# Attention in sixteen units of 256 queries with three score banks, and an end stage in chunks of 4, 4, 4, 2 and 2 tiles

## The chip, the cores and the metric

The kernel runs on one core of one Trainium2 chip. The metric is the device time of one execution in microseconds; three runs gave 979.51, 980.12 and 981.47 us, median 980.12 us. Beside them one execution was profiled, and every row below comes from it.

## The reference, cut to what matters

The input is `x` (2048 x 256, float32) and a sparse 0/1 matrix `adj` (2048 x 2048). A graph layer is added to `x`, then a transformer block with a routed feed-forward part. The change touches the attention of the block and what follows it up to the routing:

```python
h = _layernorm(x, ln1_g, ln1_b)
q, k, v = h @ wq + bq, h @ wk + bk, h @ wv + bv      # 8 heads of 32 columns
attn = softmax(q @ k.T / sqrt(32))                   # per head, 2048 x 2048
x = x + concat(attn @ v) @ wo + bo
h2 = _layernorm(x, ln2_g, ln2_b)
probs = softmax(h2 @ router_w + router_b)            # 8 experts
_, topk_idx = top_k(probs, 2)                        # later experts overwrite earlier ones
for i in range(8):                                   # the first 410 tokens that chose expert i
    out = out.at[sel].set(gelu(xi @ w1[i] + b1[i]) @ w2[i] + b2[i])
return x + out
```

## The kernel before

Five engines run their own lists of instructions, written out in program order; semaphores connect them. TensorE (PE) multiplies, VectorE (DVE) and ScalarE (ACT) read its results from eight accumulator banks of 128 x 512 float32, GpSimd (POOL) works on the main on-chip memory, SyncE (SP) issues most transfers. The stages follow each other: the graph layer (0 to some 240 us), projections, attention, routing, experts (from 810.9 us). A tile is 128 rows of the 2048; there are sixteen.

**Attention before** has eight units: four heads (one of two groups `g`) times 512 queries (`QC`, one of four columns `c`). A unit has 64 steps, one for each of 16 key tiles `kt` and four heads `h`. What a unit does:

- Row maxima (`make_max`, L801): with q and k in half precision, two heads' scores of 128 queries against 512 keys go into two neighbouring banks (`wide`), in two matmuls that use different rows of the array; DVE takes the maximum (`read_max`, L1446). 32 such items and two transposes of the result ("row", L807), which ACT copies into an extra row of the stacked q (`place_max`, L1134), make the 34 slots of a ring over the two wide buffers. They belong to the unit after; unit 0's are made ahead of the attention.
- Scores (`scores`, L817): per step one matmul, 97 rows deep (three stacked parts of 32 and the row with the maximum), 128 keys by 512 queries into bank 4 or 5 in turn. ACT takes the exponential from there into `PT` (L1192), which holds 4 key tiles of 4 x 512 columns. A score matmul waits for the exponential of two steps earlier.
- Values (`weigh`, L826): 16 times a unit, four float32 matmuls with 32 weight columns each, one head in each quarter of the array's columns, into bank 6. The trace shows each of them as two instructions, eight in a group.
- Denominators (`sum_rows`, L832): the same form with a matrix of ones into bank 7. PE does it for 5 of the 16 key tiles; the other 11 are first added up by POOL (L590, ten additions of 2048 columns), and one group takes their sum (`sum_p`).
- The end of a unit: ACT copies bank 6 out (`save_ctx`, L1158), DVE inverts bank 7 in place, 128 columns at a time, and multiplies (L1462, L1464).

Which step each piece stands at is given by tables of numbers (`RING_STEPS`, `PV_STEPS`, `ONES_STEPS`, `SUM_STEP`, `DIVIDE_STEPS`); pieces of a unit at steps past 63 stand in the unit after.

**The end stage** takes the sixteen tiles in four chunks of four (`TC`): output projection (`make_wo`, L861), addition and statistics on DVE (`sum_x2`, L1486, L1248), the inverse deviation on POOL (L536), normalisation (`norm_x2`, L1260), transposes (`turn_h2`, L872), copies on ACT that apply the gain and bias (`keep_h2`, L1152), router logits (`make_logits`, L881), ranking on DVE (`rank`), a count of places on PE (`make_pos`), slots (`give_slots`), and the scatter of the rows by POOL (`scatter`, L616). Chunks 0 to 2 stand between the steps of unit 7, the last chunk behind it: `start_last_wo` (L900), `make_end` (L906). Gain and bias on the rows that are scattered are applied separately, by POOL (L604, L607) or DVE (L1502, L1505). The first expert matmul (L985) needs the scattered rows of all chunks back from memory, transposed and split.

The exponential's order and waits on ACT, in the kernel before:

```python
act.wait_ge(s_mm, m + 1)
...
act.wait_ge(pv_done, k0 + 1)
...
A(PT[:, kt % PTK, h * QC:(h + 1) * QC], B[4 + m % 2], ACT.Exp, scale=SCALE)
```

## Time and profile before

| what | value |
|---|---|
| median of three runs | 980.12 us |
| the profiled execution, its own time | 980.06 us |
| its span, first to last instruction | 978.3 us |
| busy PE / DVE / ACT / POOL | 868.6 / 696.5 / 605.7 / 483.1 us |
| first exponential of unit 0, unit 1, unit 7 | 303.4, 362.3, 684.8 us |
| last exponential starts | 769.7 us |
| first expert matmul (L985) | 810.9 us |

A line of the profile names the source line, engine and operation, the tile written and the tiles read, the shape, how often it ran, its busy time and the mean duration of one, then the engine's idle time ahead of it and what ended most of it. A matmul's duration contains its way through the array, so the distance between the starts of two instructions tells more than their lengths. "PEld" is the loading of weights into the array.

### The profile page before, as it was taken

How to read it: one execution, taken by the hardware profiler on the slowest of the kernel's cores; microseconds unless marked ns; L12 is line 12 of the kernel's file. 1: busy time of each engine (PE TensorE's matmuls, PEld its weight loads, DVE VectorE, ACT ScalarE, POOL GpSimd, SP SyncE). 2: the span in 40 equal slices, each digit the busy share in tenths (PEclk: the TensorE clock that was granted, in tenths of full speed). 3: DMA queues.
4: the chain of work that ended last, by engine and by line, in shares of the span. 5: the costliest groups of instructions: out<-in, count | busy, mean ns of one | idle time of the engine just before them, and what ended most of it. 6: DMA issues, size and time to landing. Idle time of an engine off the chain costs nothing.

```text
span 978.3 us, 15224 instructions
## 1 busy us (share of the span) xinstructions
PE 868.6 (89%) x5624; PEld 412.3 (42%) x5624; DVE 696.5 (71%) x1259; ACT 605.7 (62%) x1106; POOL 483.1 (49%) x259
## 2 busy tenths in 40 slices
PE   2989999998897999999999999999698729899995
PEld 1858888886442222222222222222343325455552
DVE  6747888898588677778778778777644455566662
ACT  2467888885335767676767777676444406677671
POOL 1001222222233797979697988979556047122112
PEclk9999999999987999999999999999978958999998
DMA  8803348000505000000002000000000215854400
GB/s 296 238 5 133 124 143 221 1 2 9 122 1 129 1 1 1 1 1 1 1 1 86 1 1 1 1 1 1 1 0 30 101 56 180 305 188 147 140 27 33
DMA packets 53052, 66.83 MB, mean 68 GB/s; under 512 B 17548, under 2 KB 45671, under 8 KB 50932
## 3 DMA queue, kind: packets, MB, share of 16 engines
q1 hardware_dynamic: 50036, 60.10, 19.8%
q0 software_dynamic: 2944, 5.77, 1.6%
q8 instruction: 45, 0.74, 0.3%
q14 instruction: 27, 0.22, 0.1%
HBM read 44.94 MB, written 16.39 MB: 63 GB/s over the span
## 4 chain that ended last, share of the span: by engine, by line
PE 67%; DVE 10%; ACT 7%; issue 7%; POOL 5%; DMA 2%; SPq 1%; POOLq 0%; DVEq 0%; ACTq 0%
PE B L817 12%; PE B L826 11%; PE wide L801 6%; PE B L999 6%; PE B L740 6%; PE wide L985 5%; PE B L832 5%; ACT R L1192 4%; POOL scratch L590 3%; PE B L762 2%; PE B L737 2%; PE B L738 2%; DVE scratch L1331 2%; PE B L770 1%; DVE mx L1446 1%
## 5 line engine op out<-in xcount | busy, mean ns | idle before, releaser
L1192 ACT ACTIVATE R<-B 128x512 f32<-128x512 f32 x512 | 286.1, 595 | 151.5 <-PE B L817 130.9
L1446 DVE TENSOR_REDUCE mx<-wide 128x2 f32<-128x1024 f32 x256 | 300.8, 1221 | 81.0 <-PE wide L801 80.4
L590 POOL TENSOR_TENSOR scratch<-scratch,R 128x2048 f32<-128x2048 f32 x63 | 285.5, 4532 | 37.8 <-ACT R L1192 34.5
L817 PE MATMUL B<-R 97*128 97x512 f16 x512 | 183.5, 394 | 17.3 <-ACT R L1192 13.1
L826 PE MATMUL B<-R 128*32 128x512 f32 x1024 | 139.4, 615 | 0.3 <-ACT T L1158 0.3
L817 PEld LDWEIGHTS B<-R 97*128 97x128 f16 x512 | 42.9, 97 | 222.3 <-ACT R L1192 184.4
L740 PE MATMUL B<-R,scratch 128*128 128x257 f16 x768 | 127.3, 275 | 0.0
L639 POOL DMA_INDIRECT out_dram<-R x32 | 30.6, 957 | 111.9 <-DVE R L1603 104.5
L737 PE MATMUL B<-R,scratch 128*128 128x258 f16 x256 | 70.2, 274 | 14.3 <-DVE scratch L1339 9.6
L536 POOL TENSOR_TENSOR rstd<-veps,half 128x2 f32<-128x2 f32 (+1 forms) x24 | 24.8, 1034 | 113.5 <-DVE veps L1253 113.5
L740 PEld LDWEIGHTS B<-R,scratch 128*128 128x128 f16 x768 | 75.2, 98 | 10.2
L985 PE MATMUL wide<-T,R 128*128 128x410 f16 x384 | 75.1, 343 | 1.3 <-DVE T L1593 1.3
L738 PE MATMUL B<-R,scratch 128*128 128x258 f16 x256 | 70.2, 274 | 0.0
L999 PE MATMUL B<-R 128*128 128x410 f16 x384 | 68.1, 336 | 0.0
L1613 DVE TENSOR_TENSOR R<-R 128x410 f16<-128x410 f32 x64 | 37.6, 587 | 39.1 <-ACT R L1217 38.9
L1331 DVE SCALAR_TENSOR_TENSOR scratch<-scratch,cap_j,wide 128x256 f32<-128x256 f32 x128 | 55.6, 476 | 10.7 <-ACT scratch L1058 7.1
L1214 ACT ACTIVATE R<-wide,b1c 128x410 f32<-128x410 f32 x64 | 38.2, 596 | 39.2 <-PE wide L985 37.0
L1339 DVE SCALAR_TENSOR_TENSOR scratch<-scratch 128x512 f16<-128x512 f32 x64 | 46.2, 722 | 21.0 <-ACT scratch L1071 20.6
L1058 ACT ACTIVATE scratch<-R,neg_sr 128x256 f32<-128x256 f32 x128 | 57.1, 493 | 0.0
L801 PE MATMUL wide<-scratch,WG 32*128 32x512 f16 x256 | 47.8, 402 | 5.9 <-DVE mx L1446 5.9
L832 PE MATMUL B<-R,onesf 128*32 128x512 f32 x376 | 51.2, 618 | 0.0
L1065 ACT ACTIVATE scratch<-wide 128x512 f16<-128x512 bf16 x64 | 38.1, 595 | 19.4 <-PE B L740 18.9
(165 smaller groups left out, 1170.3 us busy)
## 6 DMA issues: line engine op xcount, KB each, us to landing
R<-in_adj_dram SPq DMA_DIRECT2D x8, 2048.0 KB, 9.0
R<-in_L_ffn_w_dram SPq DMA_DIRECT2D x16, 1024.0 KB, 7.2
moe_x<-blank SPq DMA_DIRECT2D x1, 3212.5 KB
moe_in<-blank SPq DMA_DIRECT2D x1, 3200.0 KB
R<-moe_x SPq DMA_DIRECT2D x8, 385.5 KB
R<-scratch SPq DMA_DIRECT2D x24, 128.0 KB, 2.4
T<-moe_in SPq DMA_DIRECT2D x8, 384.0 KB
XI<-in_x_dram SPq DMA_DIRECT2D x4, 512.0 KB, 5.4
```

The lines of the kernel that those rows point to most:

```text
L590: nc.gpsimd.tensor_tensor(p_sum, PT[:, SUM_KT[0] % PTK, :] if i == 1 else p_sum, PT[:, SUM_KT[i] % PTK, :], ALU.add).then_inc(p_summed, 1)
L737: mm(B[6 + i][:, 0:GW], Ab[:, n % 3, a:a + P], G[:, 0, jt, :], start=(jt == 0), stop=False)
L738: mm(B[6 + i][:, 0:GW], Ab[:, n % 3, a:a + P], G[:, 1, jt, :], start=False, stop=(jt == T - 1))
L740: ins = mm(B[4 + i][:, 0:D + 1], E16[:, n % 3, r, a:a + P], H[:, q, jt, 0:D + 1], start=(jt == 0 and k == 0), stop=(jt == T - 1 and k == 2))
L801: ins = mm(wide[k % 2][:, j * BANK:(j + 1) * BANK], high_of(0, g)[hi, qs], high_of(1, g)[hi, ks], start=True, stop=True)
L817: mm(B[4 + m % 2], k_stack[0:HROWS + 1, 4 * g + h, kt * P:(kt + 1) * P], q_stack[0:HROWS + 1, 4 * g + h, c * QC:(c + 1) * QC], start=True, ...
L826: ins = mm(B[6][h * DK:(h + 1) * DK, :], V[:, kt, (4 * g + h) * DK:(4 * g + h + 1) * DK], PT[:, kt % PTK, h * QC:(h + 1) * QC], start=(kt ...
L832: ins = mm(B[7][h * DK:(h + 1) * DK, :], onesf[:, :], src[:, h * QC:(h + 1) * QC], start=first, stop=last)
L985: ins = mm(B[2 + m % 2][:, 0:CAP], w1_of[e % 2][:, a, k, f * P:(f + 1) * P], xeT[e % 2][:, b, k, :], start=(n == 0 and k == 0), stop=(n == ...
L999: ins = mm(B[4 + d][:, 0:CAP], w2_of[e % 2][:, a, f, d * P:(d + 1) * P], hid[e % 2][:, b, f, :], start=(f == 0 and n == 0), stop=(f == FT ...
L1192: A(PT[:, kt % PTK, h * QC:(h + 1) * QC], B[4 + m % 2], ACT.Exp, scale=SCALE).then_inc(p_made, 1)
L1446: v.tensor_reduce(mx[:, :, :].rearrange("p (r j q) a -> p r q a j", r=2, j=2)[:, i // 16, i // 4 % 4, i % 4, :], wide[k % 2][:, :].rearran ...
```

## The change

Attention is cut into sixteen units of four heads and 256 queries (`UQ`). A unit has 32 steps, one for each key tile and pair of heads: two score matmuls of 256 columns fill one bank, and one exponential of 512 columns reads it. The score banks are three (4, 5 and 7) in turn, and a score matmul waits for the exponential of three steps earlier. Values take the left half of bank 6 and denominators its right half; a matmul with zeros (`clear_sums`, L842) clears the bank first, and the groups of both only add. `PT` holds 8 key tiles of 4 x 256 columns, in the same memory. A unit has 16 maxima items and one row. POOL's additions are 1024 columns wide with two sum buffers in turn. DVE inverts 256 columns at once into `r_den` and multiplies straight from the bank, so the ACT copy is gone. In the last unit DVE adds up the first eight key tiles, PE does the other eight.

The end stage has five chunks, of 4, 4, 4, 2 and 2 tiles. Four of them stand between the steps of the last unit and twelve steps past it, nine steps apart; the last stands behind. `norm_x2` now applies gain and bias on DVE in two instructions a tile (`centred`, `normed`), and both the transposes and the scatter take its result; the copies on ACT and the multiplications and additions on POOL for that are gone, as are two small column loads. The additions of a bias to `Z` (L1558 before), which stood on DVE between unit 0's maxima and unit 1's, now stand one by one between unit 0's maxima. Before the first exponential DVE reads unit 0's 16 items and the first three of unit 1.

```diff
+UQ = 256
...
-        PTK = 4
-        PT = R2[:, 4096:4096 + PTK * 4 * QC].rearrange("p (s n) -> p s n", s=PTK)
+        PTK = 8
+        PT = R2[:, 4096:4096 + PTK * 4 * UQ].rearrange("p (s n) -> p s n", s=PTK)
...
+        p_sum = scratch[:, 0:2048].rearrange("p (b n) -> p b n", b=2)
+        r_den = scratch[:, 4096:4352]
...
-        UNITS = (HEADS // 4) * (N // QC)
-        SUM_KT = (0, 1, 4, 5, 6, 7, 8, 10, 12, 14, 15)
-        PE_KT = (2, 3, 9, 11, 13)
+        NC = N // UQ
+        UNITS = (HEADS // 4) * NC
+        STEPS = 2 * T
...
-        RING_STEPS = (0, 1, 3, 4, 7, 7, 15, 19, 20, 22, 24, 28, 28, 31, 33, 35, 36, 39, 39, 43, 43, 45, 45, 47, 49, 49, 50, 53, 53, 55, 56, 58, 59, 62)
-        PV_STEPS = (8, 13, 16, 25, 30, 32, 38, 41, 43, 45, 49, 51, 55, 59, 64, 70)
...
+        RING_STEPS = (-3, -1, -1, 2, 4, 7, 7, 13, 14, 18, 20, 21, 24, 24, 27, 28, 29)
+        ROW_LAG = 1
...
+        PV_STEPS = (16, 16, 20, 20, 21, 24, 27, 27, 27, 28, 29, 31, 34, 36, 36, 42)
+        ONES_STEPS = (28, 28, 29, 31, 39)
+        SUM_STEP, DIVIDE_STEP = 42, 43
+        PV_LAST = (12, 13, 14, 15, 16, 18, 19, 20, 21, 22, 24, 25, 27, 29, 31, 33)
+        SUM_LAST_STEPS = (6, 8, 10, 12, 14, 16, 18)
+        END_STEP = STEPS * UNITS + 12
+        SCORE_BANK = (4, 5, 7)
...
+        CHUNKS = ((0, 4), (4, 8), (8, 12), (12, 14), (14, 16))
+        ENDS = len(CHUNKS) - 1
+        WO_STEP, STATS_STEP, NORM_STEP, TURN_STEP, ROUTER_STEP, TOP_STEP, POS_STEP, SLOT_STEP = 1, 4, 6, 9, 11, 12, 14, 16
+        STRIDE = 9
...
+                kt, pair = n // 2, n % 2
                 m = STEPS * u + n
-                if m >= 2:
-                    pe.wait_ge(p_made, m - 1)
-                mm(B[4 + m % 2], k_stack[0:HROWS + 1, 4 * g + h, kt * P:(kt + 1) * P],
-                   q_stack[0:HROWS + 1, 4 * g + h, c * QC:(c + 1) * QC], start=True, stop=True).then_inc(s_mm, 1)
+                if m >= 3:
+                    pe.wait_ge(p_made, m - 2)
+                for j in range(2):
+                    h = 4 * g + 2 * pair + j
+                    ins = mm(B[SCORE_BANK[m % 3]][:, j * UQ:(j + 1) * UQ], k_stack[0:HROWS + 1, h, kt * P:(kt + 1) * P],
+                             q_stack[0:HROWS + 1, h, c * UQ:(c + 1) * UQ], start=True, stop=True)
+                ins.then_inc(s_mm, 1)
+            def clear_sums(u):
+                if u > 0:
+                    pe.wait_ge(ctx_kept, u)
+                mm(B[6], zero16[:, 0:P], zero16[:, 0:2 * UQ], start=True, stop=False)
...
+                pe.wait_ge(p_made, STEPS * u + 2 * kt + 2)
                 for h in range(4):
-                    ins = mm(B[6][h * DK:(h + 1) * DK, :], V[:, kt, (4 * g + h) * DK:(4 * g + h + 1) * DK],
-                             PT[:, kt % PTK, h * QC:(h + 1) * QC], start=(kt == 0), stop=(kt == T - 1))
+                    ins = mm(B[6][h * DK:(h + 1) * DK, 0:UQ], V[:, kt, (4 * g + h) * DK:(4 * g + h + 1) * DK],
+                             PT[:, kt % PTK, h * UQ:(h + 1) * UQ], start=False, stop=False)
                 ins.then_inc(pv_done, 1)
-            def sum_rows(src, first, last):
+            def sum_rows(src, last):
                 for h in range(4):
-                    ins = mm(B[7][h * DK:(h + 1) * DK, :], onesf[:, :], src[:, h * QC:(h + 1) * QC], start=first, stop=last)
+                    ins = mm(B[6][h * DK:(h + 1) * DK, UQ:2 * UQ], onesf[:, :], src[:, h * UQ:(h + 1) * UQ],
...
+                w = UQ // parts_
+                for i in range(parts_):
+                    at = slice(i * w, (i + 1) * w)
+                    v.reciprocal(r_den[:, at], B[6][:, UQ + i * w:UQ + (i + 1) * w]).then_inc(sums_inverted, 1)
+                    dve.wait_ge(sums_inverted, u + i + 1)
+                    ins = v.tensor_tensor(xT[:, g, c * UQ + i * w:c * UQ + (i + 1) * w], B[6][:, at], r_den[:, at], ALU.mult)
+                    ins.then_inc(ctx_kept if u < UNITS - 1 else last_ctx_kept, 1)
...
+                    v.scalar_tensor_tensor(out=N2[:, t, :], in0=Z[:, t, :], scalar=mv[:, t, 0:1], in1=rows[:, 3, :],
+                                           op0=ALU.subtract, op1=ALU.mult).then_inc(centred, 1)
             def norm_x2(c):
                 await_rstd()
-                for t in range(c * TC, (c + 1) * TC):
-                    normalise(N2, Z, t).then_inc(normed, 1)
-            def finish_h2(c):
-                tiles = range(c * TC, (c + 1) * TC)
-                for t in tiles:
+                for t in tiles_of(c):
+                    dve.wait_ge(centred, t + 1)
+                    v.scalar_tensor_tensor(out=N2[:, t, :], in0=N2[:, t, :], scalar=rstd[:, t:t + 1], in1=rows[:, 4, :],
+                                           op0=ALU.mult, op1=ALU.add).then_inc(normed, 1)
...
+            for u, k in ring_at(-1):
+                read_max(u, k)
+                if u == 0 and k < T:
+                    step(v.tensor_tensor(Z[:, k, :], Z[:, k, :], rows[:, 2, :], ALU.add))
...
+            divide_ctx(UNITS - 1, 2)
+            sum_x2(ENDS)
+            norm_x2(ENDS)
+            rank(ENDS)
+            give_slots(ENDS)
+            finish_x12(ENDS)
```

On TensorE in the steady part, in unit 2 of the kernel before, from about its tenth step: scores (L817), maxima (L801), values (L826), denominators of a tile (L832).

```order
L817 MATMUL B<-R 128x512 x3
L826 MATMUL B<-R 32x512 x4
L817 MATMUL B<-R 128x512 x2
L801 MATMUL wide<-scratch,WG 128x512 x2
L817 MATMUL B<-R 128x512
L826 MATMUL B<-R 32x512 x4
L817 MATMUL B<-R 128x512 x2
L832 MATMUL B<-R,onesf 32x512 x4
L817 MATMUL B<-R 128x512
L801 MATMUL wide<-scratch,WG 128x512 x2
```

After, the same engine, in a steady unit from its step 15: scores are L834, maxima L817, the clearing matmul L842, values L848.

```order
L834 MATMUL B<-R 128x256 x4
L842 MATMUL B<-blank 128x512
L848 MATMUL B<-R 32x256 x8
L834 MATMUL B<-R 128x256 x4
L817 MATMUL wide<-scratch,WG 128x512 x2
L834 MATMUL B<-R 128x256 x4
L817 MATMUL wide<-scratch,WG 128x512 x2
L848 MATMUL B<-R 32x256 x8
L834 MATMUL B<-R 128x256 x2
L817 MATMUL wide<-scratch,WG 128x512 x2
L848 MATMUL B<-R 32x256 x4
L834 MATMUL B<-R 128x256 x6
```

Scores stand as pairs of 256 columns in runs of one to three steps, and the value groups of 256 columns, which begin only in the second half of a unit, stand in twos and threes.

On TensorE at the end of attention before: values and denominators of the last tiles, the sum, then the last chunk's output projection, transposes, logits and counts.

```order
L832 MATMUL B<-R,onesf 32x512 x4
L826 MATMUL B<-R 32x512 x4
L832 MATMUL B<-R,onesf 32x512 x4
L832 MATMUL B<-scratch,onesf 32x512 x4
L900 MATMUL wide<-wqkvo,T 128x256 x4
L906 MATMUL wide<-wqkvo,T 128x256 x4
L872 MATMUL wide<-identf,R 128x128 x8
L881 MATMUL wide<-rw,T 128x8 x8
L889 MATMUL wide<-scratch,tri 128x32
L890 MATMUL wide<-scratch,ones 128x32
```

After, from the last value groups (L848), denominators (L854) on:

```order
L848 MATMUL B<-R 32x256 x4
L854 MATMUL B<-R,onesf 32x256 x4
L854 MATMUL B<-scratch,onesf 32x256 x4
L901 MATMUL wide<-identf,R 128x128 x4
L908 MATMUL wide<-rw,T 128x8 x4
L917 MATMUL wide<-scratch,tri 128x16
L918 MATMUL wide<-scratch,ones 128x16
L934 MATMUL wide<-wqkvo,T 128x256 x2
L939 MATMUL wide<-wqkvo,T 128x256 x2
L901 MATMUL wide<-identf,R 128x128 x4
L908 MATMUL wide<-rw,T 128x8 x4
L917 MATMUL wide<-scratch,tri 128x16
L918 MATMUL wide<-scratch,ones 128x16
```

A chunk of two tiles (transposes L901, logits L908, counts L917 and L918) now stands between the last denominators and the last chunk's projection (L934, L939), and the last chunk has half the instructions.

## Rows read from the trace of the kernel before

**Rows 1.** Busy time by stage: stretch, length; PE, PEld, DVE, ACT, POOL, clock, DMA.
```profile
303.40:362.30 58.90, 53.22 (x304) 11.92 (x303) 42.75 (x47) 37.70 (x66) 41.07 (x10) 0.91 0.12 28
410.90:464.60 53.70, 52.31 (x322) 12.21 (x320) 42.52 (x43) 38.27 (x68) 45.31 (x10) 1.00 0.00 1
684.80:774.00 89.20, 74.07 (x437) 30.87 (x437) 43.10 (x150) 41.74 (x75) 44.38 (x48) 0.89 0.07 24
774.00:810.90 36.90, 12.54 (x54) 9.28 (x51) 22.93 (x71) 6.15 (x8) 12.37 (x12) 0.60 0.29 99
810.90:978.30 167.40, 152.74 (x888) 87.98 (x888) 97.64 (x154) 103.42 (x171) 46.05 (x46) 0.96 0.42 142
```

**Rows 2.** Groups by line of one steady unit, 410.9 to 464.6 us.
```profile
L590 POOL TENSOR_TENSOR scratch<-scratch,R 128x2048 f32<-128x2048 f32 x9 | 40.8, 4530 | 4.9 <-ACT R L1192 4.4
L1446 DVE TENSOR_REDUCE mx<-wide 128x2 f32<-128x1024 f32 x33 | 38.8, 1221 | 10.2 <-PE wide L801 10.2
L1192 ACT ACTIVATE R<-B 128x512 f32<-128x512 f32 x65 | 36.4, 595 | 15.0 <-PE B L817 12.1 <-POOL scratch L590 2.1
```

**Rows 3.** TensorE in order of time in that unit: start, length, instructions.
```profile
419.50 1.06 PE L826 MATMUL B<-R 128*32 128x512 f32 x8
420.50 0.39 PE L817 MATMUL B<-R 97*128 97x512 f16 x1
420.82 0.60 PE L801 MATMUL wide<-scratch,WG 32*128 32x512 f16 x4
...
422.67 0.61 PE L817 MATMUL B<-R 97*128 97x512 f16 x2
423.21 1.06 PE L832 MATMUL B<-scratch,onesf 128*32 128x512 f32 x8
424.21 0.61 PE L817 MATMUL B<-R 97*128 97x512 f16 x2
425.29 0.39 PE L817 MATMUL B<-R 97*128 97x512 f16 x1 [0.47 <-ACT R L1192]
```

**Rows 4.** TensorE in order of time, first projections.
```profile
32.98 2.15 PE L678 MATMUL B<-scratch,T 128*128 128x260 f16 x18
34.97 0.82 PE L678 MATMUL wide<-scratch,T 128*128 128x258 f16 x6
```

**Rows 5.** All engines in order of time, the passage into attention.
```profile
259.42 1.13 PE L770 MATMUL B<-wqkvo,T 128*128 128x256 f32 x4
...
286.26 1.98 PE L762 MATMUL B<-T,wqkvo 128*128 128x512 f32 x4
...
301.27 6.41 DVE L1558 TENSOR_TENSOR Z<-Z,rows 128x256 f32<-128x256 f32 x16
...
303.40 2.24 ACT L1192 ACTIVATE R<-B 128x512 f32<-128x512 f32 x4
```

**Rows 6.** Groups by line on TensorE, last unit, 684.8 to 774 us.
```profile
L861 PE MATMUL wide<-wqkvo,T 128*128 128x256 f32 x48 | 14.5, 430 | 6.6 <-DVE Z L1486 6.6
...
L881 PE MATMUL wide<-rw,T 128*128 128x8 f32 x48 | 6.2, 265 | 0.0
```

**Rows 7.** All engines in order of time, after the last attention work.
```profile
774.17 0.97 DVE L1462 RECIPROCAL B<-B 128x128 f32<-128x128 f32 x1 [4.91 <-PE B L832]
...
778.97 1.41 DVE L1486 TENSOR_TENSOR Z<-wide,Z 128x256 f32<-128x256 f32 x4
...
783.47 1.43 DVE L1260 TENSOR_SCALAR R<-Z,mv,rstd 128x256 f32<-128x256 f32 x4 [1.16 <-POOL rstd L536]
...
784.95 1.97 PE L872 MATMUL wide<-identf,R 128*128 128x128 f32 x8 [5.14 <-DVE R L1260]
...
787.78 3.58 PE L881 MATMUL wide<-rw,T 128*128 128x8 f32 x16 [0.87 <-ACT T L1152]
...
796.62 1.20 POOL L616 DMA_INDIRECT moe_in<-Z,slot_s  x1 [7.93 <-DVE slot_s L1552]
...
801.67 0.97 POOL L616 DMA_INDIRECT moe_in<-Z,slot_s  x1 [0.30 <-issue]
```

More of the change, by code:

```diff
@@ L254, in gnn_moe_kernel @@
         slots_made = sem("slots_made")
-        scattered = [sem(f"scattered{i}") for i in range(4)]
+        scattered = [sem(f"scattered{i}") for i in range(5)]
         w_in = [sem(f"w_in{i}") for i in range(2)]
@@ new lines, in gnn_moe_kernel @@
+        SUM_LAST = (0, 1, 2, 3, 4, 5, 6, 7)
+        PE_LAST = tuple(k for k in range(T) if k not in SUM_LAST)
+        SUM_OPS = len(SUM_KT) - 1
+        ITEMS = 16
+        SLOTS_A_UNIT = ITEMS + 1
+        RING_STEPS = (-3, -1, -1, 2, 4, 7, 7, 13, 14, 18, 20, 21, 24, 24, 27, 28, 29)
[4 more added lines that the diff above has]
+        PV_LAST = (12, 13, 14, 15, 16, 18, 19, 20, 21, 22, 24, 25, 27, 29, 31, 33)
@@ new lines, in sum_step, with ring_at, place_at, step @@
+        def sum_step(u):
+            return pv_step(u, T - 1) if u == UNITS - 1 else STEPS * u + SUM_STEP
+        def ring_at(st):
+            return [(u, k) for u in range(UNITS) for k in range(SLOTS_A_UNIT)
+                    if (max(-1, STEPS * (u - 1) + RING_STEPS[k]) if u > 0 else -1) == st]
+        def place_at(st):
+            def step(u):
+                first = STEPS * (u - 1) + RING_STEPS[ITEMS]
+                return first + ROW_LAG if u > 0 and first >= 0 else -1
+            return [u for u in range(UNITS) if step(u) == st]
@@ L623, in _ @@
+            for c in range(ENDS):
+                make_x12(c)
+                inv_std(*CHUNKS[c + 1])
                 scatter(c)
-                if c + 2 < CHUNKS:
-                    finish_h2(c + 2)
-            pool.wait_ge(x12_pool, T - TC)
-            pool.wait_ge(x12_dve, TC)
+            scatter(ENDS)
+            pool.wait_ge(x12_pool, CHUNKS[ENDS][0])
+            pool.wait_ge(x12_dve, wide_of(ENDS))
             pool.wait_ge(xe_in[0], 32)
@@ L1481, in sum_x2 @@
             def sum_x2(c):
-                tiles = range(c * TC, (c + 1) * TC)
-                for t in tiles:
-                    bank = B[t % 2] if c < CHUNKS - 1 else B[t - tiles[0]]
+                tiles = tiles_of(c)
+                for j, t in enumerate(tiles):
+                    bank = B[t % 2] if c < ENDS else B[j]
                     dve.wait_ge(wo_done, t + 1)
@@ L1574, in _ @@
-            for q in range(4):
-                divide_ctx(UNITS - 1, q)
-            sum_x2(CHUNKS - 1)
-            norm_x2(CHUNKS - 1)
-            finish_h2(CHUNKS - 1)
-            rank(CHUNKS - 1)
-            give_slots(CHUNKS - 1)
+            for st in range(END_STEP + 1):
+                for u, k in ring_at(st):
+                    read_max(u, k)
+                if st >= DIVIDE_STEP and (st - DIVIDE_STEP) % STEPS == 0 and (st - DIVIDE_STEP) // STEPS < UNITS - 1:
+                    divide_ctx((st - DIVIDE_STEP) // STEPS, 1)
+                for i in range(1, len(SUM_LAST)):
+                    if SUM_LAST_STEPS[i - 1] == st - (LAST - STEPS):
+                        sum_probs(i)
+                for stage, first in ((sum_x2, STATS_STEP), (norm_x2, NORM_STEP), (rank, TOP_STEP), (give_slots, SLOT_STEP)):
+                    if stage_of(st, first) is not None:
+                        stage(stage_of(st, first))
```

438 lines of the change are left out of this document (184 added, 254 removed).

## The prediction

> **What bounds the kernel now.** I read the table by stage first [rows 1]. In a steady unit PE is busy 52.3 of 53.7 us at the full 2.4 GHz, while POOL shows 45.3, DVE 42.5 and ACT 38.3: PE sets the pace, but no other engine has more than a third to spare. Then the groups of that unit [rows 2]: ACT's exponentials wait for score matmuls (12.1 us) and DVE's maxima for theirs (10.2), so both hang on PE. The order in time [rows 3] tells what PE's time is made of. A score matmul alone takes 0.32 us to the next start (420.50 to 420.82), two take 0.54 (422.67 to 423.21). So 512 columns cost 0.215 us, and each change from one form of matmul to another adds 0.107. A group of values or denominators takes 1.00 (419.50 to 420.50, 423.21 to 424.21): four passes of 0.213 and 0.147 for the change. At 424.21 a run of scores gets ahead of the exponentials, and the next comes 0.54 us late (1.08 for two; idle 0.47 shown at 425.29): with two banks PE can't be further ahead. Units 1 to 7 begin 53.75 us apart.
>
> The rest [rows 1, 5 to 7]: unit 0 took 58.9 us, because sixteen bias additions (6.41 us) held DVE back from its maxima; the last unit, with three chunks of the end stage, took 89.2, PE being busy 74.1; from there to the first expert matmul 36.9 us pass in one chain with little beside it.
>
> **The steady part.** Columns stay; what changes is the number of pieces. From the order of both programs, for a unit before: 64 score matmuls in 42 runs, 32 maxima pairs in 26 runs, 22 groups, two rows. By the costs above 13.7 + 4.5, 6.8 + 2.8, 22 x 1.00 and 2 x 0.54 make 50.9 us, 2.8 short of the measured 53.7: waits for exponentials, mostly. For a unit after: 64 matmuls of 256 columns in 15 runs (6.9 + 1.6 = 8.5), 16 pairs of maxima in 13 runs (3.4 + 1.4 = 4.8), 22 groups in 12 runs (22 x 0.427 + 12 x 0.147 = 11.2), a row (0.54), the clearing (0.32): 25.3 us. Twice that is 50.7, so halving the units costs PE nothing in changes of form: the groups stand together in twos and threes. To this come waits: half of 2.8 would be 1.4; the third bank removes what stands at 424.21 [rows 3], but a unit's first half now holds few groups, so that there ACT, 0.55 us a step (four exponentials in 2.24) [rows 5], is as long as PE. I take 0.9: **26.2 us** a unit, with 25.5 and 27.5 as ends.
>
> Does a 256-column matmul hide its weight load? For scores a row tells it [rows 4]: 18 matmuls of 260 columns, each with its own weights, begin 1.99 us apart as a whole (32.98 to 34.97), 0.1106 each, 260 columns at 2.4 GHz being 0.108. The Trainium skill, page "TensorE: Matmul & The Clock Gate", Part 3, The mechanism, says that a weight load overlaps a matmul under way only where it goes to another row group. All 18 use the same rows, so this trace speaks against the rule here; the first rival has what it would cost. For groups of 32 weight columns in float32 no row has 256 columns. At 512 the second set of loads is covered by a stream of 0.427 us; after, the stream is 0.213. Lower end nothing; upper end one exposed set per set, at the price of a change of form, 0.107, twice a group. I take nothing, as in the nearest row, and keep the other as a rival.
>
> The others in a unit after: POOL ten additions of 1024 columns, half of 4.53 each, 22.7 us; DVE 16 maxima at 1.2, a maximum of maxima, an inversion of 256 columns (twice 0.97) and a product, 22 us; ACT 32 x 0.55 and the row's copy of 1.0, 18.6. None passes 25.3, but DVE and POOL are within 3.5 us of it.
>
> **The way in** [rows 5]. Before, 32 maxima lay ahead of the first exponential at 303.4. After, 16 + 3 do, with the sixteen additions (0.40 each) among them. From 257.7 on: ten value projections, whose PE part with one item is 1.4 us (1.13 with its tail, and 0.32), go at DVE's 1.22 + 0.40 = 1.62, so 16.2; eight q/k projections go at PE's 1.9 + 0.3 + 0.1 = 2.3, so 18.4; then the row, its copy and the first scores, 3.2 as before. Sum 295.5, **7.9 us earlier**. Ends: 3 (the clock or stack loads hold it) and 11. Unit 0 then is rid of the 6.4 us on DVE, has fewer groups, but its 14th step waits for the transfers of the last stack, which before began at 303.8, behind the last projection's split, and took 9 us: I take 27.0 us, between 25.5 and 30.
>
> Unit 15 begins at 295.5 + 27.0 + 14 x 26.2 = **689.3 us**. Before, unit 7 began at 684.8, with twice as much attention left.
>
> **The last unit.** PE's work: scores 6.9 + 25 x 0.107 = 9.5; 31 groups in 20 runs, 13.2 + 2.9 = 16.2; clearing 0.3; fourteen output projections at 14.5/12 = 1.21 [rows 6], 16.9; logits at 6.2/12 = 0.52 a tile, 7.2; transposes at 0.29 a tile (3.5 us for twelve, a smaller group of that view), 4.1; counts 1.5. Sum 55.7. DVE: 43.1 before [rows 1], less 7.0 for its three additions and 5.0 for the divisions, is 31.1 for twelve tiles, so 36.3 for fourteen; the second normalising instruction and its wider form 7.5; seven additions of 1024 columns 8.2; one division 2.3: 54.3 us. Two engines of the same length that wait for each other in turn: before, PE's waits were 15.1 of 89.2 us. After, the transposes, logits, ranking and slots of the 2-tile chunk also stand bare behind the last denominators, 7 us of which 2.5 are in PE's sum. 55.7 + 4.5 and 5 of other waits: **65 us**, ends 57 and 75. Attention's end, where the last chunk's projection starts: 754.3, against 774.0.
>
> **The tail** [rows 7]. From 774.17 to the end of the last scatter (801.67 + 0.97) are 28.5 us. What goes by tile: division 4.8 (to 778.97), additions and statistics 2.8, normalising 1.43, transposes 1.97, copies 1.6, logits 3.58, maxima and indices 1.1, scatters 6.0 (what has no row of its own is a smaller row of that view): 23.3, and half of it goes, 11.6. The two-step normalisation gives back 0.1 (its first half lies under POOL's 1.16). The gain and bias on DVE (3 us) lay beside the transposes anyway, and the additions moved behind the slots lie under the scatter, whose cover is the reload. So 36.9 - 11.5 = 25.4, with 23 and 29 as ends. First expert matmul: 754.3 + 25.4 = 779.7 against 810.9.
>
> The experts' 167.4 us have no changed instruction and keep their length; weights for the first two come in during attention. The stage before attention loses two small loads that nobody waits for. **Sum:** 31.2 us less than the profiled execution's 980.06: **949 us**. Its time is 0.06 below the median of the runs, so the same number stands for both. The likeliest case's own range is 938 to 960 (U between 25.7 and 26.9, the last unit 60 to 70).
>
> **Rivals.**
> - The weight loads of the 32-column groups show. Each of 22 groups a unit pays 2 x 0.107: 4.7 us a unit, 15 units and 31 groups in the last, 77 us: 1026 us, slower. It decides from 0.09 us a group on (31.2 us over some 360 groups). Should the loads of the scores show as well, 64 a unit would pay 0.107 instead of 15 runs, 5.2 us a unit more, where before 22 matmuls of a unit of twice the length would, 2.4 us in all: 8 x (10.4 - 2.4) = 64 us on top, 1090; but [rows 4] exclude it nearly. (That is what the Trainium skill's rule named above amounts to.) For: nothing in the trace has this form at 256 columns, eight loads and eight matmuls then fall in 0.43 us. Against: [rows 4], and the 0.853 in four passes of [rows 3], where nothing is lost between the sets.
> - The rings close. DVE's maxima have only two slots, seven of a unit's items and the division fall in its first half (7 x 1.2 + 2.3 = 10.7 us of about 12), and the new unit's values wait at step 16 for that division, as both halves of the one bank come free together. A slip of 1 us a unit gives 15, and the same in the last unit 5 to 8: 970 us. For: DVE and POOL are both near 22.5 of 26. Against: the 10 us that DVE waits in [rows 2].
> - PE is never late. Waits of 0.2 instead of 0.9 give 10 us, a last unit of 58 seven more: 932 us. For it: PT holds twice the key tiles by number, three banks; against: the bound of ACT in the first half.
> - The cut does not do what it says: the last unit is bound by the chain of DVE and POOL per chunk, four chunks of 19 us, 76 instead of 65, and 3 lost on the way in: 963 us, inside the second rival's reach.
>
> **Chances.** 949 (938 to 960): 0.50. Rings or end chain, 961 to 979: 0.22. PE never late, under 938: 0.18. Loads show, slower: 0.08 (0.01 of it with those of the scores). Nothing gained on the whole: 0.02. The range that leaves out two in ten is 930 to 975. About 0.2% is what a measurement of this kernel can tell from no change, 2 us here: faster 0.90, same 0.02, slower 0.08.
>
> **What would show it.** The distance of unit starts, 26.2 us, or 25.5 or 31. A group of eight value instructions alone should take 0.57 us to the next start; 0.7 or more is the first rival. A run of scores over two steps should take 0.54. The first exponential at 295.5; unit 15's at 689; the last chunk's first projection at 754; first expert matmul at 780. ACT's wait for PE falls below 12.1 us per 512 queries if the third bank works. DVE's idle ahead of maxima near zero would be the second rival. I am wrong if the graph stage or the experts differ by more than 2 us, since I gave them no change.

## The result, and the profile after

The changed kernel took **963.42 us** (median of four, 963.25 to 964.20) against 979.82 (977.41 to 981.47): a ratio of 0.9836, with a 95% interval of 0.9815 to 0.9858. Predicted were 949 us and a range of 930 to 975. Direction and range held. The number was 14.4 us too low, and the likeliest case (938 to 960) missed: errors of both signs met in it. The gain, 1.6%, is clear of the spread of these eight times.

The experiments below ran on three other chips, where the kernel before took 977.0 to 989.6 us (medians 984.8 to 988.8). So a total stands with its ratio to the kernel before on the same chip, and what an edit is worth is read from the lengths of stages in one profiled execution. For those there is a measure of chance: in six executions with the same order of work in the last unit (the kernel after twice, and four kernels that change something elsewhere) it took 68.2 to 69.0 us from its start to the last exponential, and 109.6 to 111.9 us to the first expert matmul.

The busy times by stage, answering [rows 1] (stretch, length; PE, PEld, DVE, ACT, POOL, granted clock, DMA share, GB/s), are the way in, unit 0, fourteen units, the last unit up to the last chunk's projection, the tail up to the first expert matmul, the experts:

```profile
257.70:293.60 35.90, 33.83 (x128) 15.48 (x127) 30.94 (x36) 15.89 (x30) 18.39 (x20) 1.00 0.45 104
293.61:322.19 28.58, 28.23 (x235) 11.24 (x234) 20.09 (x19) 18.39 (x33) 22.03 (x10) 0.76 0.25 56
322.19:678.74 356.55, 356.55 (x3930) 156.71 (x3929) 294.99 (x264) 254.47 (x463) 329.75 (x141) 1.00 0.02 8
678.74:760.85 82.11, 59.56 (x460) 36.41 (x458) 47.93 (x185) 25.72 (x44) 27.53 (x29) 0.80 0.12 42
760.85:790.58 29.73, 9.87 (x32) 6.17 (x33) 17.09 (x50) 2.54 (x5) 11.23 (x11) 0.50 0.24 77
790.58:961.50 170.92, 155.74 (x888) 89.15 (x888) 97.53 (x154) 103.41 (x171) 46.63 (x46) 0.94 0.41 139
```

The third row is the steady part: PE is busy in every microsecond, at full clock. The fourth is where the gain went: 22.5 us in which PE does nothing, and a clock of 0.80 when it works. Against the kernel before:

| stretch | before | predicted | after |
|---|---|---|---|
| first exponential at | 303.4 | 295.5 | 293.6 |
| unit 0 (256 queries) | 58.9 for 512 | 27.0 | 28.6 |
| fourteen units after it | 53.75 for 512 | 366.8 | 356.6 |
| last unit | 89.2 for 512 | 65 | 82.1 |
| tail | 36.9 | 25.4 | 29.7 |
| experts | 167.4 | 167.4 | 170.9 |

The spans differ by 16.8 us: 9.8 from the way in, 3.4 from all of attention, 7.2 from the tail, less 3.5 in the experts. (The first maxima start at 258.79 us where they started at 257.72 before. From there the way in is 10.9 us shorter, and 1.1 are lost ahead of it.) The 3.4 hide two large numbers: up to the point where the last 512 queries begin (654.2) 20.8 us were gained, and 17.5 given back behind it.

The groups of one steady unit, 347.7 to 373.2 us, answering [rows 2]:

```profile
L621 POOL TENSOR_TENSOR scratch<-scratch,R 128x1024 f32<-128x1024 f32 x10 | 23.6, 2360 | 1.6 <-ACT R L1214 0.9
L1465 DVE TENSOR_REDUCE mx<-wide 128x2 f32<-128x1024 f32 x17 | 20.2, 1222 | 4.0 <-PE wide L817 3.9
L1214 ACT ACTIVATE R<-B 128x512 f32<-128x512 f32 x32 | 17.2, 599 | 7.3 <-PE B L834 3.7 <-PE B L854 2.4 <-issue 1.0
```

And TensorE in order of time in it, answering [rows 3]:

```profile
348.06 0.39 PE L817 MATMUL wide<-scratch,WG 32*128 32x512 f16 x2
348.38 0.64 PE L848 MATMUL B<-R 128*32 128x256 f32 x8
348.95 0.61 PE L834 MATMUL B<-R 97*128 97x256 f16 x4
349.50 0.39 PE L817 MATMUL wide<-scratch,WG 32*128 32x512 f16 x2
349.81 1.07 PE L848 MATMUL B<-R 128*32 128x256 f32 x16
350.82 0.83 PE L834 MATMUL B<-R 97*128 97x256 f16 x6
351.58 0.60 PE L817 MATMUL wide<-scratch,WG 32*128 32x512 f16 x4
```

A group of eight value matmuls alone takes 0.57 us to the next start (348.38 to 348.95), two groups 1.00 (349.81 to 350.82): 0.43 more, which is four passes of 256 columns at 2.4 GHz. No weight load shows. The first rival (0.7 or more for a group alone) is gone. So is the second: DVE still idles 4.0 us a unit ahead of its maxima, where that rival had named near zero. Six score matmuls take 0.76 (350.82 to 351.58), three steps with no stall between them.

### The profile page after: what moved, and what is told of

It reads as the page before. It is cut to its first block, busy times and chain, and to the rows that moved or that the text cites. A ratio compares the mean times of both kernels' runs of the same rounds, so it can differ in the third digit from the quotient of the medians.

```text
span 961.5 us, 19244 instructions
## 1 busy us (share of the span) xinstructions
PE 862.7 (90%) x7530; PEld 496.1 (52%) x7530; DVE 703.2 (73%) x1253; ACT 590.2 (61%) x1100; POOL 505.2 (53%) x318
## 4 chain that ended last, share of the span: by engine, by line
PE 75%; DVE 9%; issue 5%; ACT 3%; POOL 3%; DMA 2%; SPq 1%; POOLq 0%; DVEq 0%; ACTq 0%
PE B L834 14%; PE B L848 14%; PE wide L817 8%; PE B L1028 6%; PE B L758 5%; PE wide L1014 5%; PE B L854 4%; PE B L780 3%; PE B L755 2%; PE B L756 2%; DVE scratch L1353 2%; PE wide L890 2%; PE B L788 2%; ACT scratch L1087 1%; POOL moe_x L650 1%
## 5 line engine op out<-in xcount | busy, mean ns | idle before, releaser
L1214 ACT ACTIVATE R<-B 128x512 f32<-128x512 f32 x512 | 275.7, 599 | 146.6 <-PE B L834 90.7
L1465 DVE TENSOR_REDUCE mx<-wide 128x2 f32<-128x1024 f32 x256 | 304.2, 1222 | 67.2 <-PE wide L817 65.7
L621 POOL TENSOR_TENSOR scratch<-scratch,R 128x1024 f32<-128x1024 f32 x135 | 318.6, 2360 | 18.1 <-ACT R L1214 8.5
L834 PE MATMUL B<-R 97*128 97x256 f16 x1024 | 160.9, 281 | 0.0
L848 PE MATMUL B<-R 128*32 128x256 f32 x2048 | 150.9, 394 | 0.0
L834 PEld LDWEIGHTS B<-R 97*128 97x128 f16 x1024 | 79.9, 99 | 101.9 <-ACT R L1214 50.4
L758 PEld LDWEIGHTS B<-R,scratch 128*128 128x128 f16 x768 | 75.3, 98 | 10.5
L848 PEld LDWEIGHTS B<-R 128*32 128x32 f32 x2048 | 48.5, 110 | 59.5 <-ACT R L1214 32.5
L1014 PEld LDWEIGHTS wide<-T,R 128*128 128x128 f16 x384 | 38.1, 99 | 29.0 <-issue 4.5
L1028 PEld LDWEIGHTS B<-R 128*128 128x128 f16 x384 | 37.2, 98 | 29.9 <-issue 1.9
## 6 DMA issues: line engine op xcount, KB each, us to landing
R<-in_adj_dram SPq DMA_DIRECT2D x8, 2048.0 KB, 10.4
```

The lines of the kernel that those rows point to most:

```text
L621: nc.gpsimd.tensor_tensor(p_sum[:, u % 2], PT[:, SUM_KT[0] % PTK, :] if i == 1 else p_sum[:, u % 2], PT[:, SUM_KT[i] % PTK, :], ALU.add).t ...
L758: ins = mm(B[4 + i][:, 0:D + 1], E16[:, n % 3, r, a:a + P], H[:, q, jt, 0:D + 1], start=(jt == 0 and k == 0), stop=(jt == T - 1 and k == 2))
L834: ins = mm(B[SCORE_BANK[m % 3]][:, j * UQ:(j + 1) * UQ], k_stack[0:HROWS + 1, h, kt * P:(kt + 1) * P], q_stack[0:HROWS + 1, h, c * UQ:(c + ...
L848: ins = mm(B[6][h * DK:(h + 1) * DK, 0:UQ], V[:, kt, (4 * g + h) * DK:(4 * g + h + 1) * DK], PT[:, kt % PTK, h * UQ:(h + 1) * UQ], start=F ...
L1014: ins = mm(B[2 + m % 2][:, 0:CAP], w1_of[e % 2][:, a, k, f * P:(f + 1) * P], xeT[e % 2][:, b, k, :], start=(n == 0 and k == 0), stop=(n == ...
L1028: ins = mm(B[4 + d][:, 0:CAP], w2_of[e % 2][:, a, f, d * P:(d + 1) * P], hid[e % 2][:, b, f, :], start=(f == 0 and n == 0), stop=(f == FT ...
```

## The last unit: what PE waits for

The waits of that stretch in the kernel after (engine and line, what it waited for: us in total, times, longest), and then TensorE in order of time where the first chunk is normalised:

```profile
DVE Z L1501 <- PE wide L890: 18.3, 8, 4.7
PEld wide L901 <- DVE R L1511: 9.5, 3, 5.2
PE wide L901 <- DVE scratch L1555: 7.4, 3, 4.4
PE wide L917 <- DVE junk L1546: 5.0, 2, 2.9
```

```profile
686.16 0.63 PE L834 MATMUL B<-R 97*128 97x256 f16 x4
691.74 1.97 PE L901 MATMUL wide<-identf,R 128*128 128x128 f32 x8 [4.95 <-DVE R L1511]
693.51 0.63 PE L834 MATMUL B<-R 97*128 97x256 f16 x2
694.07 1.08 PE L848 MATMUL B<-R 128*32 128x256 f32 x8
```

DVE waits for PE's projections (L1501), and PE for DVE: for the norm (L1511), for the reading of the counts (L1555), for the ranking (L1546). PE reaches the transposes (L901) at 686.8 and has nothing else it may do: what stands behind them in its order (scores, groups, projections) is ready. DVE gets to the second half of the norm (L1511) only after statistics, centring and one addition of probabilities:

```profile
687.30 1.67 DVE L1504 SCALAR_TENSOR_TENSOR R<-Z,mv,rows 128x256 f32<-128x256 f32 x4
687.54 1.12 POOL L567 TENSOR_TENSOR rstd<-veps,half 128x4 f32<-128x4 f32 x1 [6.66 <-DVE veps L1275]
688.89 1.22 DVE L1492 TENSOR_TENSOR scratch<-R 128x1024 f32<-128x1024 f32 x1
690.02 1.67 DVE L1511 SCALAR_TENSOR_TENSOR R<-R,rstd,rows 128x256 f32<-128x256 f32 x4
```

The inverse deviation was there at 688.66. After the 4.95 us of waiting the clock is halved: the group at 694.07 takes 1.08 where it takes 0.64 at full clock. So a wait as long as this one is paid twice. **First theory:** the last unit is long because PE's order puts a wait for DVE where the answer is not yet there. **Rivals:** PE's and DVE's sheer work; the fifth chunk.

**Stages later.** Only the steps of the stages behind the norm change:

```
-  NORM, TURN, ROUTER, TOP, POS, SLOT = 6,  9, 11, 12, 14, 16    END_STEP + 12
+  NORM, TURN, ROUTER, TOP, POS, SLOT = 6, 11, 13, 14, 16, 18    END_STEP + 14
```

> The kernel after with the transposes, logits, ranking, counts and slots of each chunk two steps later, the output projections, statistics and norm left where they are. First theory (PE stands at the transposes for a norm that is late: idle of 4.9 us before those of the first chunk and 2.3 before the others, and half the clock after each): the idle goes and the last exponential comes 5 to 9 us earlier; the last chunk of the four may end 0 to 4 us later behind it: the run is 955 to 961 us. Rival, that the chain of a chunk from projection to slots bounds the last unit whatever the order on PE: the run stays at 963 to 966 us.

Measured: 949.75 us, ratio to the kernel before 0.9639 (0.9575 to 0.9703). The profiled execution took 957.89, with a unit 0 of 34.7 us instead of 28.6 (see "The way in"); the four others took 948.8 to 950.9. From unit 15's start to the last exponential pass 58.5 us instead of 68.9, and to the first expert matmul 101.3 instead of 111.8. That is 10.4 us, more than the 5 to 9 that I expected. The run's waits, and then the busy times of the two stretches (up to the last exponential, and on to the last projection):

```profile
PEld wide L901 <- DVE R L1511: 2.7, 2, 1.7
PE wide L917 <- DVE junk L1546: 8.7, 4, 3.8
```

```profile
685.16:743.70 58.54, 46.51 (x395) 27.30 (x397) 40.51 (x140) 20.00 (x37) 19.89 (x19) 0.91 0.04 15
743.70:756.80 13.10, 9.19 (x72) 6.30 (x65) 6.31 (x46) 5.19 (x8) 7.32 (x10) 0.57 0.59 199
```

The wait of the weight loads for the norm fell from 9.5 to 2.7 us, the clock rose from 0.83 (the same stretch of the kernel after) to 0.91. No instruction was taken away, so sheer work isn't what bounded it. The chain of a chunk isn't either: that rival had the time unchanged. What is late next is the ranking (L1546), ahead of the counts (L917).

**One addition instead of seven.**

```
-  SUM_LAST = (0, 1, 2, 3, 4, 5, 6, 7)   SUM_LAST_STEPS = (6, 8, 10, 12, 14, 16, 18)
+  SUM_LAST = (0, 1)                     SUM_LAST_STEPS = (6,)
```

> The kernel after with one addition of probabilities on DVE in the last unit instead of seven; the six key tiles go to PE as groups of ones. DVE loses 6 x 1.22 = 7.3 us, PE gains 6 groups of 0.43 to 0.57 = 2.6 to 3.4 us. First theory (DVE late at the norm makes PE idle, and its clock falls after it): the last unit gets 3 to 7 us shorter than 82.1, the run 957 to 961 us. Rival, that PE's own work at its clock bounds the last unit: 3 us longer, 966 us.

Measured: 957.76 us (ratio 0.9713, 0.9644 to 0.9782); 65.4 us to the last exponential instead of 68.9. The total alone would not tell this edit from the kernel after (0.9713 to 0.9854 when it was run again), but 65.4 lies outside the 68.2 to 69.0 of unchanged order. PE got six groups more and the unit 3.5 us shorter: the first theory. DVE's time ahead of an answer counts, PE's own doesn't yet.

**Four chunks.**

```
-  CHUNKS = ((0, 4), (4, 8), (8, 12), (12, 14), (14, 16))
+  CHUNKS = ((0, 4), (4, 8), (8, 12), (12, 16))
```

> The kernel after with the end stage in four chunks of four tiles; the last two output projections of the third and fourth tile wait as before for the last division. First theory, that the last unit is long because DVE and PE wait for each other in the first three chunks: the last exponential stays within 3 us of 747.6, the bare chain of the 2-tile chunk (9.5 us from 752.7 to 762.2) goes, and the tail grows by 10 to 12 us: the run is 963 to 967 us. Rival, that the fifth chunk itself is what made the last unit 82 us: the last exponential comes 6 us or more earlier, and the run is 957 us or less.

Measured: 961.94 us (958.65 to 966.67; ratio 0.9768, 0.9694 to 0.9841). From unit 15's start to the last exponential 68.0 us instead of 68.9; the bare stretch from there to the last chunk's projection 7.3 instead of 13.2; the tail 35.6 instead of 29.7. Together 110.8 against 111.8, and unchanged order alone gives 109.6 to 111.9. The rival is out: the last exponential came 0.9 us earlier, not 6. But the tail grew by 5.8 us where the first theory had 10 to 12. So the small last chunk makes the tail 5.8 us shorter and costs 6.8 ahead of it; the difference is within chance.

## The steady units: is it the third bank?

```
-  SCORE_BANK = (4, 5, 7)      PE waits for exponential m - 3 before the scores of step m
+  SCORE_BANK = (4, 5)         ... m - 2
```

> The kernel after with two score banks instead of three (banks 4 and 5 in turn, PE waits for the exponential of two steps back); all else as it is. First theory, that the steady units got shorter than predicted because the third bank lets PE stand three steps ahead of ScalarE: a unit grows from 25.54 us to 26.5 or more, fourteen of them 14 us or more, the run 963.4 + 15 = 978 us. Rival, that the gain comes from the groups standing together in twos and threes and from 256-query units alone: a unit stays within 0.2 us of 25.54 and the run at 963 to 967 us.

Measured: 1026.05 us, ratio 1.0422 (1.035 to 1.0494). A unit takes 29.87 us instead of 25.54. TensorE in order of time shows where:

```profile
357.41 0.61 PE L834 MATMUL B<-R 97*128 97x256 f16 x4
358.50 0.39 PE L834 MATMUL B<-R 97*128 97x256 f16 x2 [0.47 <-ACT R L1214]
358.82 0.60 PE L817 MATMUL wide<-scratch,WG 32*128 32x512 f16 x4
```

A run of three steps of scores takes 1.41 us (357.41 to 358.82) instead of 0.76; there are six in a unit, 3.9 us. The five runs of two steps together lose 0.4. That is the whole 4.3. The direction was the first theory's, the size four times what it expected: I had taken the stalls of the kernel before [rows 3], where three steps together were rare. The new order is full of them. Groups and maxima stand together to save changes of form, and so do scores. Third bank and new order are one edit: without the bank the order is 40 us slower than the kernel before on the same chip. What the bank would give under the old order was not tried.

## The way in

```
-  for each ring slot: read_max; if unit 0 and k < 16: one bias addition
+  for each ring slot: read_max;   then the sixteen bias additions
```

> The kernel after with the sixteen bias additions (0.40 us each on DVE) behind all maxima of the way in again, as they lay in the kernel before, instead of one behind each. First theory, as in the prediction, that behind the maxima they hold DVE back from unit 0 and that among them they lie mostly beside PE's work: the first exponential stays within 2 us of 293.6 or comes up to 3 us earlier, unit 0 takes 4 to 6 us more than 28.6, the run is 965 to 968 us. Rival, that their place is worth nothing and the 9.8 us of the way in come from sixteen maxima instead of thirty-two alone: first exponential and unit 0 together stay within 1 us of 322.2, the run 963 us.

Measured: 971.54 us (ratio 0.9835, 0.9778 to 0.9892). The first exponential is at 293.4, unit 0 takes 39.8 us. The additions were free among the maxima and cost a lot behind them, more than expected. TensorE, DVE and POOL in order of time:

```profile
295.81 11.22 DVE L1567 TENSOR_TENSOR Z<-Z,rows 128x256 f32<-128x256 f32 x14
...
298.19 4.88 POOL L621 TENSOR_TENSOR scratch<-scratch,R 128x1024 f32<-128x1024 f32 x2
...
307.07 4.62 DVE L1465 TENSOR_REDUCE mx<-wide 128x2 f32<-128x1024 f32 x4
...
308.35 0.61 PE L817 MATMUL wide<-scratch,WG 32*128 32x512 f16 x2 [11.00 <-DVE mx L1465]
```

PE waited 11 us. Sixteen additions took 6.4 us in the kernel before [rows 5]; here three of them took 2.55 to 2.58 us each, exactly while POOL's three additions of probabilities ran (2.35 to 2.40 each), and the others 0.41. DVE stood still for the length of each. The Trainium skill, page "SBUF — State Buffer", section "Who interferes with whom", says that a DVE instruction with two inputs in SBUF contends with a GpSimd instruction that reads SBUF, and calls the contention an exclusive lock; this trace agrees. The maxima, which read PSUM, keep their 1.22 us beside POOL.

**The clock of unit 0.** In the kernel after PE waits 2.07 us for the row's copy (L1163) at 290.6 and soon after works at half clock. The same work in the same order took 28.4 to 28.6 us in seven profiled executions and 34.7 in two others. Busy times of the kernel after and then of the run with the later stages, whose unit 0 is unchanged:

```profile
300.00:304.00 4.00, 4.00 (x18) 1.31 (x17) 2.58 (x3) 3.21 (x8) 3.84 (x3) 0.50 0.38 85
308.00:312.00 4.00, 4.00 (x44) 1.80 (x44) 3.58 (x3) 2.51 (x6) 2.69 (x2) 1.00 0.00 0
```

```profile
300.00:304.00 4.00, 4.00 (x18) 1.31 (x17) 2.58 (x3) 3.21 (x8) 3.84 (x3) 0.50 0.44 102
320.00:324.00 4.00, 4.00 (x45) 1.39 (x38) 1.44 (x3) 0.29 (x1) 2.90 (x2) 0.70 0.00 0
```

PE is busy all the time in both; in one the clock is back by 308, in the other after 320. To see whether the idle is the cause, I filled it:

```
+  if (u, k) == (1, 1): ten matmuls of zeros, 512 columns, into bank 6 (2.1 us)
```

> The kernel after with ten matmuls of zeros (512 columns, half precision, into the bank that the first unit clears anyway; 2.1 us at full clock) on PE where it waits 2.07 us for the row of maxima ahead of unit 0. First theory, that this idle is what takes the clock to half for most of unit 0: the granted clock stays 1.0 through 293 to 322 us, unit 0 takes 25.3 to 26.5 us instead of 28.6 (and instead of the 34.7 of two executions), the run is 960 to 961 us, with less spread between executions. Rival, that the clock falls for another reason there (transfers, or the first exponentials' slow start): unit 0 stays at 28.4 or 34.7 us and the run at 963 or 955 to 970 us.

Measured: 959.71 us (958.12 to 963.04; ratio 0.9759, 0.9693 to 0.9825), unit 0 26.9 us in the profiled execution. The clock now stays at 1.00 up to 296 us, and falls all the same some 4 us later than it did, at the next short waits for maxima:

```profile
292.00:296.00 4.00, 3.47 (x22) 1.41 (x20) 2.64 (x4) 2.85 (x5) 1.15 (x1) 1.00 0.56 127
296.00:300.00 4.00, 3.24 (x20) 1.47 (x20) 4.00 (x4) 3.25 (x7) 3.55 (x2) 0.86 0.93 211
```

Half of the theory holds: without the 2.07 us of waiting the clock doesn't fall there, in either of the two kernels that were filled. But that only moves the fall. With the zeros in the combined kernel of the section "Together" unit 0 took 34.4 us, so they don't decide which length comes.

> The kernel with the three edits together (chunk stages later, one addition on DVE in the last unit, third expert's loads ahead) and the ten matmuls of zeros ahead of unit 0. First theory: 939.5 less 2.5 to 9 us by execution, 931 to 938 us. Rival (the zeros change nothing): 938 to 945 us.

Measured: 943.42 us (942.48 to 944.41; ratio 0.9581, 0.9518 to 0.9644). The rival's number: the zeros gave nothing that can be told here. What decides between the two lengths stays open. One difference shows in the nine traces with the same work: in the seven short ones the clock fell 0.1 to 1.1 us after the first exponential, in the two long ones 1.2 and 1.35 us after it. That it is the cause isn't shown.

> The kernel after, unchanged, on the same chip as the three runs before. If unit 0 has two lengths by execution (28.6 and 34.7 us, seen with the same work in it), the single times fall into two groups some 6 us apart, or the median lies near 963 or near 969 us; if the two lengths came from the edits of those kernels, all times lie within 1.5 us of 963.4.

Measured: 961.75 us as median, with single times of 960.79, 961.66, 961.84 and 967.12. One of four lies 5 to 6 us apart, so a spread of that size comes with unchanged code. It fits the two lengths of unit 0; that execution has no trace of its own, so that it lay in unit 0 isn't shown.

## The experts: 3.5 us from unchanged code

TensorE in order of time in the second expert, the kernel before first, then the kernel after:

```profile
843.91 1.36 PE L960 MATMUL wide<-identf,T 128*128 128x128 f32 x8 [3.31 <-DMA T<-moe_in]
845.21 8.52 PE L999 MATMUL B<-R 128*128 128x410 f16 x48
```

```profile
824.52 2.20 PE L989 MATMUL wide<-identf,T 128*128 128x128 f32 x8 [3.82 <-DMA T<-moe_in]
826.66 10.25 PE L1028 MATMUL B<-R 128*128 128x410 f16 x48
```

Both wait for the third expert's rows, one 3.31 us, the other 3.82. In the kernel before the clock stays full, in the kernel after it is 0.50 for the next 5.5 us: eight transposes take 2.20 instead of 1.36, the second layer 10.25 instead of 8.52.

It isn't the half microsecond of difference that did it. In the seven other profiled executions with this order of loads the same wait was 2.83 to 4.12 us, and each time the clock was halved at it or up to 2 us behind it, for 3.4 or 6.8 us. The shortest, in the run with the zeros ahead of unit 0:

```profile
820.41 1.78 PE L993 MATMUL wide<-identf,T 128*128 128x128 f32 x8 [2.83 <-DMA T<-moe_in]
```

```profile
821.10:824.50 3.40, 3.40 (x13) 1.69 (x13) 1.95 (x3) 2.79 (x4) 0.00 (x0) 0.50 1.06 387
```

The experts took 169.2 to 172.6 us in these eight. Of the kernel before there is one trace, so whether its clock always stays full there isn't known. Why the rows are late stands on SP's queue: their load is queued behind the first two experts' token rows, which wait until all sixteen scatters of POOL are done.

```
-  wait x_scattered; load_xslot(0); load_xslot(1);  for e: load_w(e+2), load_xe(e+2), ...
+  load_w(2), load_xe(2);  wait x_scattered; load_xslot(0); load_xslot(1);  then e = 1 on
```

> The kernel after; on SP's queue the weights and input rows of the third expert are issued ahead of the wait for the last scatter of the token rows, so that only the loads of the first two experts' token rows stand behind it. First theory, that the experts lost 3.5 us because the third expert's rows land just too late (PE idle 3.8 us at 824.52) and the clock falls to half for 5.5 us after it: the second expert's stretch goes from 25.5 to 18.9 us, the experts from 170.9 to about 164.3, the run to 957 us. Rival, that the transfers themselves are the limit there (DMA share 0.9 to 1.06 between 811 and 830): the wait moves or stays and the experts keep 168 to 171 us, the run 961 to 963 us.

Measured: 959.44 us (954.02 to 962.71; ratio 0.9706, 0.9640 to 0.9771), with the longer unit 0 in the profiled execution. The experts took 165.2 us instead of 170.9; the second expert's stretch 20.5 instead of 25.5. TensorE there:

```profile
821.97 0.41 PE L1000 MATMUL B<-identf,scratch 128*128 128x128 f32 x2 [1.43 <-DVE R L1609]
826.63 1.30 PE L990 MATMUL wide<-identf,T 128*128 128x128 f32 x8
```

The transposes come with no wait for a transfer. The first theory holds: in all five profiled executions with this edit the experts took 163.8 to 165.2 us. A wait of 1.43 us on DVE's output rows stands in the same expert; with the old order of loads it was 0.9 to 1.7 us in six executions and missing in two.

## Together: a version that beats both

> The kernel after with three edits of the runs before together and one more: transposes, logits and ranking of a chunk two steps later, counts and slots three; one addition of probabilities on DVE in the last unit instead of seven; the third expert's weights and rows issued ahead of the wait for the token rows' scatters. First theory (idle and half clock on PE come from coupling in one order, and what PE waits for in the last unit is now the ranking, 8.7 us): the last unit up to the last exponential 54 to 57 us instead of 68.9, experts about 164, the run 940 to 944 us. Rival, that with the order mended PE's own work bounds the last unit (46.5 busy of 58.5 us): one addition instead of seven then adds 3 us of groups and gives nothing: 58 to 61 us up to the last exponential, the run 946 to 949 us.

Measured: **940.30 us** (937.71 to 945.24), ratio to the kernel before 0.9536 (0.9473 to 0.9599); the kernel after had 0.9783 (0.9713 to 0.9854) when it was run again in this series. The two intervals, each against runs of the kernel before on the same chip, don't meet. The last unit up to the last projection, the tail, the experts:

```profile
677.65:744.28 66.63, 55.22 (x507) 33.57 (x506) 41.12 (x179) 25.29 (x44) 25.66 (x28) 0.92 0.15 52
744.28:774.24 29.96, 9.88 (x33) 6.17 (x34) 17.34 (x50) 2.54 (x5) 11.41 (x12) 0.50 0.24 81
774.24:938.90 164.66, 152.18 (x888) 87.98 (x888) 97.25 (x154) 103.07 (x171) 47.12 (x46) 0.97 0.43 143
```

54.5 us up to the last exponential, as the first theory had it; the stretch is 66.6 us where the prediction had 65. The kernel with the zeros, which has the same last unit, took 51.7 us up to the last exponential and 93.3 to the first expert matmul, so here one execution can lie 3 us from the next.

> The kernel with the three edits together, but with the seven additions on DVE in the last unit as in the kernel after. First theory, that DVE still holds PE up there: the last unit takes 56.5 to 58.5 us up to the last exponential instead of 54.5, the run 942 to 944 us. Rival, that under the later stages DVE's additions are hidden and PE's groups are what counts: 52 to 54.5 us, the run 937 to 940 us.

Measured: 947.70 us (942.29 to 955.66; ratio 0.9652, 0.9576 to 0.9729). To the last exponential 57.6 us against 54.5, and 51.7 with the zeros. The first theory: DVE's seven additions still hold PE up. The size stays between 3 and 6 us; the medians of the two runs, 7.4 us apart on two chips, are spread too wide to give it.

> As the run before it, with the end stage in four chunks of four tiles instead of five. First theory, that the fifth chunk pays once the chunks' chains lie beside attention: the bare stretch behind the last exponential is 13 us with five and 9 with four, the tail 29.7 against 35.6, so four chunks are 2 us slower. Rival, that it costs as much as it saves, as under the first order (1.0 us apart the other way): within 1 us, or four chunks faster by 1 to 3 us.

Measured: 940.77 us (940.40 to 944.86; ratio 0.9547, 0.9490 to 0.9604), 0.5 us beside five chunks. From unit 15's start to the first expert matmul 96.3 us against 96.6, and 93.3 with the zeros. The rival: under either order the fifth chunk costs about as much as it saves, and no gain or loss of it is clear of chance.

## Why the prediction was right, and where it was wrong

- **Way in**, 7.9 us forecast, 9.8 measured: within its ends. That the additions lie free among the maxima was right; what they cost behind them was undersized, as I had not seen that POOL can stop them.
- **Unit 0**, 27.0 forecast, 28.6 measured. The reason given, the wait for the last stack's transfers, did not occur; the clock, 0.76 over the unit, was the reason.
- **Steady unit**, 26.2 forecast, 25.54 measured. The sum of PE's pieces, 25.3, was right to 0.2 us, and so was the price of a form change. The 0.9 us of waits was the wrong term: it was taken from a fear for ACT in the first half, and PE shows no idle there at all. Over fourteen units this was worth 10.2 us, half of the third rival.
- **Last unit**, 65 forecast, 82.1 measured: the mis-sized term. PE's work was forecast at 55.7 and is 59.6 at a clock of 0.80; DVE's at 54.3 and is 47.9. What failed is "4.5 and 5 of other waits": there were 22.5. I took the waits of the kernel before (15.1 of 89.2) as a guide and didn't lay the stages' steps against DVE's work. In the first chunk PE's order held 1.95 us of work between the last projection (next start 684.84) and the transposes (reached at 686.8), while DVE needed 6.7 us for the last sum, statistics, centring, an addition of probabilities and the norm. The run with the stages two steps later gave 10.5 of the 17 us back, one addition instead of seven another 3 to 4.
- **Tail**, 25.4 forecast, 29.7 measured. Against [rows 7] it runs thus: the division starts 2.37 us behind the last projection instead of 0.17; from it to the transposes 7.3 us instead of 10.8; on to the logits 1.6 instead of 2.8; on to the first scatter 6.2 instead of 8.8; on to the reload 5.5 instead of 7.4; on to the experts 6.8 as before. So 9.4 us were saved where 11.5 were forecast, because a ranking of two tiles isn't half of one of four; and 2.2 were lost since the division stands in DVE's order behind the fourth chunk's slots. Some 1.0 of the 2.2 goes with POOL: as its two additions for the fourth chunk began and ran (761.73 to 763.08), three slot instructions took 0.54, 0.42 and 0.55 us, where the last chunk's took 0.16 to 0.18:

```profile
761.03 0.17 DVE L1553 SCALAR_TENSOR_TENSOR scratch<-wide,scratch 128x16 f32<-128x16 f32 x1 [0.32 <-PE wide L918]
761.32 0.54 DVE L1557 TENSOR_TENSOR scratch<-scratch 128x16 f32<-128x16 f32 x1
763.22 0.95 DVE L1479 RECIPROCAL scratch<-B 128x128 f32<-128x128 f32 x1
```

- **Experts**, no change forecast, 3.5 us longer: wrong, by more than the 2 us I had named as a sign of error. Unchanged code held a wait of some 3 us on a late load, and with the new kernel the clock fell at it in all eight traces.
- The fourth rival had named 963 us. Its number is the measured one by chance: it needed a last unit of 76 us and a way in 3 us short, and neither came.

## What to carry to other kernels

When stages are woven into a loop on several in-order engines, don't add up each engine's work and a share for waits. Lay the step of each wait against what the engine waited for has in its order up to there; here, stages that came two steps later took no instruction more and gave ten microseconds. Buffers and order belong together: a third bank is worth what the runs that need three are worth. And give unchanged code a term of its own if TensorE waits in it: the clock can fall at that wait in one kernel and not in the other.
